# Tile sums of a mixture of experts, four to five slots later and in three pieces

### Which function is being tuned?

```python
x = layernorm(x + attention(x))
probs = softmax(x @ gate_w.T)
top_w, top_idx = top_k(probs, 8)
top_w = top_w / sum(top_w, axis=-1)
comb = sum(one_hot(top_idx, 32) * top_w)          # weight of each expert, per row
for gate_up_w_e, down_w_e, w_e in experts:
    g, u = split(x @ gate_up_w_e.T, 2)
    acc = acc + (u * silu(g) @ down_w_e.T) * w_e
out = layernorm(x + acc)
```

### What was edited?

The slots between which a group's tiles are spread move from 76–130, 132–170, 172–194 and 196–208 to 80–135, 136–175, 176–199 and 200–204. In its slot, `total` is called three times: the first addition comes between `lower` and `gated`, the second and third between `gated` and `times_up`, and the rest where the whole was. The loop's length becomes 204. A block's copy that VectorE makes before the first sum's slot (`y_on_vector`) follows the first number, so four more slots have it.

```diff
-TILES = [(SLOT0[g + 1] + 4, SLOT0[g + 2] + 2) for g in range(NG - 1)] + [(S + 4, S + 16)]
+TILES = [(SLOT0[g + 1] + 8, SLOT0[g + 2] + 7) for g in range(NG - 1)] + [(S + 8, S + 12)]
...
-            def total(q):
+            def total(q, part):
...
+                if part == 0:
+                    if q == 0:
+                        wait(dve, s_scat, 512 * NB)
+                    wait(dve, s_yg[q % NYG], 16 * TOPK * (q // NYG + 1))
+                    V.tensor_tensor(rows[:, 0:4, :], rows[:, 0:4, :], rows[:, 4:8, :], ALU.add).then_inc(s_cmb, 1)
+                elif part == 1:
+                    wait(dve, s_cmb, at + 1)
+                    V.tensor_tensor(rows[:, 0:2, :], rows[:, 0:2, :], rows[:, 2:4, :], ALU.add).then_inc(s_cmb, 1)
+                    wait(dve, s_cmb, at + 2)
+                    wait(dve, s_os[q % (2 * NT)], 16 * (q // (2 * NT)))
+                    V.tensor_tensor(a, rows[:, 0, :], rows[:, 1, :], ALU.add).then_inc(s_cmb, 1)
+                else:
...
                 odd_job(i, e, 0)
                 if 1 <= k <= S:
                     lower(k - 1)
+                for q in TILES_AT.get(k, ()):
+                    total(q, 0)
                 if k < S:
                     gated(k)
+                for q in TILES_AT.get(k, ()):
+                    total(q, 1)
                 odd_job(i, e, 1)
                 if k < S:
                     times_up(k)
                 for q in TILES_AT.get(k, ()):
-                    total(q)
+                    total(q, 2)
                     if q >= NT:
                         last_norm(q - NT)
```

More of the change, by code:

```diff
@@ new lines, in total @@
+                if part == 0:
[10 more added lines that the diff above has]
+                else:
+                    wait(dve, s_cmb, at + 3)
+                    V.tensor_tensor(a, a, rcb[:, :], ALU.mult).then_inc(s_cmb, 1)
+                    wait(dve, s_cmb, at + 4)
+                    wait(dve, s_x1r[r], 16 * (q // 2 + 1))
+                    V.tensor_tensor(a, a, x1r[:, r, :], ALU.add).then_inc(s_cmb, 1)
+                    wait(dve, s_cmb, at + 5)
+                    V.bn_stats(st2, a).then_inc(s_cmb, 1)
+                    wait(dve, s_cmb, at + 6)
+                    V.bn_aggr(lmv[:, q % (2 * NT), :], st2).then_inc(s_cmb, 1)
+                    if q % NT == NT - 1:
+                        half = q // NT % 2
+                        wait(dve, s_cmb, at + 7)
+                        wait(dve, s_rs2, q // NT)
+                        V.tensor_scalar(lve[:, half * NT:(half + 1) * NT], lmv[:, half * NT:(half + 1) * NT, 1], EPS, None,
+                                        ALU.add).then_inc(s_ve2, 1)
```

### Where does the old version spend its time?

The page is one execution under the profiler, slowest core; times in us unless marked ns, Lnnn a source line. Parts: engine busy times, 40 slices in busy tenths (PEclk is TensorE's granted clock), DMA queues, the critical chain, the costliest instruction groups (busy, mean ns, idle before and its releaser), DMA issues.

```text
span 2434.7 us, 57839 instructions
## 1 busy us (share of the span) xinstructions
PE 2024.7 (83%) x18031; PEld 1451.6 (60%) x18031; DVE 1641.3 (67%) x3492; ACT 1561.8 (64%) x3171; POOL 1125.8 (46%) x1110
## 2 busy tenths in 40 slices
PE   4888888888888888888779999998898997989780
PEld 3454544444544444445448788887787886778660
DVE  4677777777777677777635655655677775776673
ACT  2566665656645555555547677777787886878670
POOL 1005345543455345554353013002777757775775
PEclk7899999999989999989989999999899999999995
DMA  5456566656667666657847679888999998999893
GB/s 174 131 163 218 177 216 226 228 184 193 207 218 259 223 205 226 219 183 239 279 169 266 195 247 330 265 271 283 324 355 314 321 307 283 323 315 293 281 298 113
DMA packets 330817, 591.90 MB, mean 243 GB/s; under 512 B 47168, under 2 KB 168416, under 8 KB 328416
## 3 DMA queue, kind: packets, MB, share of 16 engines
q1 hardware_dynamic: 251232, 400.17, 50.6%
q0 software_dynamic: 53760, 159.45, 19.3%
q10 hardware_dynamic: 25536, 28.58, 3.6%
HBM read 326.68 MB, written 299.50 MB: 257 GB/s over the span
## 4 chain that ended last, share of the span: by engine, by line
PE 32%; POOL 18%; DVE 14%; issue 13%; DMA 11%; ACT 6%; SPq 4%; ACTq 1%; DVEq 1%; POOLq 0%
POOL stacks L759 16%; DMA qk_parts<-pbuf 4%; DVE mn L1484 3%; PE ps L876 3%; PE ps L935 3%; PE ps L1008 3%; PE ps L923 3%; PE ps L901 3%; PE ps L989 2%; PE ps L991 2%; PE ps L990 2%; DMA stacks<-qk_parts 2%; SPq L591 2%; PE ps L825 2%; ACT work L1143 2%
## 5 line engine op out<-in xcount | busy, mean ns | idle before, releaser
L1143 ACT ACTIVATE pT<-ps 128x1024 f16<-128x1024 f16 (+4 forms) x1408 | 825.5, 599 | 419.7 <-PE ps L925 287.4
L743 POOL DMA_INDIRECT x_sorted<-xhl,idx x512 | 532.4, 1040 | 415.2 <-DVE xhl L1555 263.7
L759 POOL DMA_INDIRECT stacks<-y_sorted,idx x512 | 522.7, 1021 | 396.7 <-DMA y_sorted<-work 196.3
L1484 DVE TENSOR_REDUCE mn<-ps 128x1 f32<-128x512 f32 (+3 forms) x704 | 416.0, 633 | 93.4 <-PE ps L903 89.0
L989 PE MATMUL ps<-pT,gu_hi 128*128 128x256 f16 x1536 | 425.4, 277 | 14.3 <-issue 7.9
L990 PE MATMUL ps<-pT,gu_hi 128*128 128x256 f16 x1536 | 424.8, 277 | 0.0
L991 PE MATMUL ps<-pT,gu_lo 128*128 128x256 f16 x1536 | 424.3, 276 | 0.0
L923 PE MATMUL ps<-stacks 99*128 99x512 bf16 (+3 forms) x1024 | 310.2, 317 | 67.1 <-ACT pT L1143 44.7
L901 PE MATMUL ps<-stacks 96*128 96x512 bf16 (+3 forms) x1024 | 290.8, 317 | 62.6 <-DMA stacks<-qk_parts 35.8
L1051 PE MATMUL ps<-dn,vx 128*128 x768 | 212.1, 276 | 80.6 <-DVE vx L1647 54.3
L925 PE MATMUL ps<-maskk,identb 128*128 128x128 bf16 x1024 | 232.9, 228 | 0.0
(11 more groups left out here) (229 smaller groups left out, 3634.0 us busy)
## 6 DMA issues: line engine op xcount, KB each, us to landing
y_sorted<-work SPq DMA_DIRECT2D x288, 256.0 KB
stacks<-qk_parts SPq DMA_DIRECT2D x128, 384.0 KB
x_sorted<-zeros_h SPq DMA_DIRECT2D x132, 288.0 KB
stacks<-x_sorted SPq DMA_DIRECT2D x88, 288.0 KB, 4.0
y_sorted<-yev SPq DMA_DIRECT2D x96, 256.0 KB
qk_parts<-pbuf SPq DMA_DIRECT2D x62, 384.0 KB
pT<-x_sorted SPq DMA_DIRECT2D x70, 288.0 KB
pbuf<-x_sorted SPq DMA_DIRECT2D x70, 288.0 KB, 5.3
```

The source lines that it names most:

```text
L743: pool.indirect_dma_start(xsort[g][:, :], bass.IndirectOffsetOnAxis(ap=at, axis=0), xhl_rows[:, t, :], None).then_inc(s_scat, 16)
L759: pool.indirect_dma_start(yg[:, r, k, :].bitcast(I32), None, ysort[g][:, :], bass.IndirectOffsetOnAxis(ap=at, axis=0)).then_inc(s_yg[r], 16)
L1143: return nc.scalar.activation(o, i, f, **k)
L1484: V.tensor_reduce(mn[:, tt, h0:h0 + nh], ps[:, odd_bank("max", at, m), 0:nh * n].rearrange("p (a n) -> p a n", a=nh), axis=AX.X, op=ALU.ma ...
```

### How long did it take before?

| what | us |
|---|---|
| time, median of 3 runs | 2444.79 (2440.87 to 2453.05) |
| the profiled execution's own time | 2436.65 |
| its span | 2434.7 |
| busy TensorE / VectorE / ScalarE / GpSimd | 2024.7 / 1641.3 / 1561.8 / 1125.8 |
| gathers, first start and last start | 1684.3 and 2422.4 |
| last matmuls of the gate, start | 2367.7 |

### What did the forecast say?

Gathers were to become the limit once GpSimd's group-end waits went: 36.0 us there plus some 5 us at the last group, of which 41 us about 30 were counted, giving 2415 us, range 2394 to 2440 us.

### Did it help?

The edit saved 1.6% of the run time.

| kernel | median us | range |
|---|---|---|
| before | 2445.86 | 2440.87 to 2453.05 (4 runs) |
| after | 2406.99 | 2406.52 to 2411.04 (4 runs) |

The change makes the kernel faster: the ratio of after to before is 0.9843, with a 95% interval of 0.9815 to 0.987, or 38.9 us of the medians. The profiled execution of after took 2411.04 us and spans 2409.2 us.

What follows compares the result with a forecast made beforehand.

Steps and rivals of the forecast that it cites:

- The limit: GpSimd's gathers bound the kernel once its waits at two group ends go, capping the gain there at 36.0 us.
- the predicted 41 us: GpSimd's 36.0 us at two group ends plus some 5 us at the last group, from a sum planned later.
- The term that was mis-sized: Beside the gathers, DMA engines 0.95 busy and closer slots bring later blocks and gathers; about 30 of 41 us counted.
- The reason that was wrong in part: Four more slots, some 20 us, exceed the longest wait of 8.7 us, so most of VectorE's 62.7 us should go.
- The split: In the expert slots, the sum in pieces keeps single blocks of VectorE work short; no separate size given.
- The other side: Later sums free the three gather buffers later; last gather some 15 us later, 2460 us; slower by over 0.5%: 0.07.

### Why was the prediction right, and which of its terms were not?

**The main cause** is where the sums of a group's last tiles were planned. VectorE works in program order, so an expert slot can't pass a sum whose gather has not landed. The old plan spread a group's sums up to the next group's first slot (the 28 tiles of the first group are gathered and summed beside the expert slots 72 to 127 of the second, and their sums stood in slots 76 to 128). So the last expert slots of a group had to wait until nearly the last gathers of the group before had landed, and GpSimd, which takes some 10.9 us for a tile (294.8 us for 27), could begin the next group only when those slots' blocks were stored. GpSimd therefore stood still at each of the three group ends: 17.77, 18.22 and 11.24 us, 47.2 us together. With the sums running on for five slots into the next group, the last sum that stands in the group's own slots (up to 127 in the first case) is that of tile 24 and not of tile 26. From that sum's start to the next group's first gather the time hardly changed: 23.6 us before (1983.39 to 2006.98 us), in which GpSimd was still gathering for 5.8 us and stood still for 17.8, and 23.4 us after (1985.03 to 2008.43 us), in which GpSimd was still working for 17.35 us and 6.05 are left. At the other two group ends nothing is left. With tile 27's sum alone moved by three slots, tile 26's stayed where it was, and so did the stop (24.3 us from its start, 19.75 of them idle).

Seven kernels show that this idle time is what the time follows, whatever else is done. The time from the first gather to the last is that of the profiled execution; less the idle time, it is 691 to 698 us in all seven:

| kernel | slots of the sums | sum | GpSimd idle at group ends, us | first to last gather, us | median, us |
|---|---|---|---|---|---|
| before | 76–130 and so on | whole | 47.2 | 738.1 | 2442 to 2446 |
| three pieces alone | 76–130 | pieces | 46.7 | 743.1 | 2441.6 |
| only each group's last sum 3 slots later | 76–130 | whole | 45.2 | 738.7 | 2441.7 |
| first slots alone later | 80–130 | pieces | 48.4 | 746.1 | 2449.0 |
| last slots alone later | 76–135 | whole | 10.8 | 703.9 | 2398 to 2409 |
| both later | 80–135 | whole | 0.9 | 697.7 | 2401.1 |
| the change | 80–135 | pieces | 6.1 | 700.3 | 2407.0 |

**What limits it.** It was said that the gathers become the limit once GpSimd no longer waits at the group ends, which caps the gain at 36.0 us there, with some 5 us more at the last group. The limit was right: 41 us of idle time went, and 37.8 us came out between the first and the last gather. That the predicted 41 us met the 41 that went is luck in part: at the first two group ends some 30 of the 36.0 us went, and at the last all of the 11.24 us, where 5 had been counted. That GpSimd's own issuing is the limit was shown by adding to it: one more operation of 1.05 us behind each of the 64 tiles' gathers, 67.2 us in all, made the kernel 58.9 us longer (2465.89 us). The Trainium skill ("Perfetto Trace Analysis", section "What 'DMA-bound' means") names the sequencer that issues as one of the places where a kernel is bound by DMA, seen as a track that is solid with DMA instructions; this case agrees, with a gather of 0.95 us in every 1.25 us on GpSimd's line.

**The term that was mis-sized.** Of the 41 us, 11 were taken off because the DMA engines were already 0.95 busy and closer slots should turn part of the gain into later blocks and later gathers. Only 3.4 us were lost, and not there: the DMA engines went to 0.97 and 0.98 busy and to 333 GB/s, tile 27 started 296.0 us behind tile 0 where it had been 294.8 us, and the issuing of all gathers took GpSimd 518.9 us where it had been 522.7 us; what GpSimd has more are 4.6 us of short waits for VectorE. Hence 2407.0 us and not 2415.

**The reason that was wrong in part.** The gain was put down to room: four more slots are some 20 us, more than the longest wait of 8.7 us, so VectorE's waits for gathers should go. They went (62.7 to 1.6 us), and so did 33.3 us of waits for GpSimd's roots that had not been counted. But room at a group's start does nothing: with the first slots alone moved the waits summed to 66.7 us, and the ratio was 1.0014. Nor is the size of those waits the gain: 62.7 + 33.3 = 96 us of VectorE's waits gave 38. VectorE also waits elsewhere in their place: for ScalarE 106.9 us beside the slots up to the last (1684 to 2345 us) where it had been 42.8 us (1684 to 2381 us). Its waits are no measure of the cost; here the cost is what they kept from GpSimd, the stores for which it stood still.

**The split.** It was said to keep single blocks of VectorE's work short. Alone it left the time where it was (ratio 1.0005, 0.9989 to 1.002), though TensorE's waits for VectorE's halves fell from 54.3 to 6.0 us: VectorE's waits for gathers rose from 62.7 to 97.0 us, and TensorE waited 42.1 us for ScalarE and 14.5 us for VectorE at other matmuls. The later slots without it took 2401.1 us, with it 2407.0 us; the two were timed in different sets of runs, and the ratios to before, 0.9822 (0.9803 to 0.9842) and 0.9843 (0.9815 to 0.987), overlap, so a cost of the split is not shown. The Trainium skill ("Perfetto Trace Analysis", section "Optimizing Scalar/DVE Operations") says that where these engines cause bubbles on others without being saturated, breaking up instructions may let work be done sooner. This case shows no gain from it: the bubbles moved to other matmuls, and GpSimd's stops at the group ends, which the time follows, stayed at 46.7 us.

**The other side**, 2460 us by buffers that are freed too late, did not come. After the change GpSimd waited for a sum to free a buffer for 0.96 us at most at any one place.

What stays open is why the 6.05 us at the first group's end are 0.91 us without the split, and through which of the engines' orders the 21 to 24 us from the last sum in a group's slots to the next group's first gather run: moving the one sum behind it left the first two stops at 19.75 and 17.67 us, so it isn't that sum with what stands behind it, but the parts were not separated further.

### What carries over to other kernels?

Where a paced producer (here GpSimd's gathers) and a pipeline in program order feed each other group by group, look first at the idle time of the producer at the borders: here that is what was won, and not the larger sum of waits on the engine that runs ahead of it. Plan the consumers of a group's last items past the border, far enough that the next group's inputs are finished while the producer still works on this one; where the first consumers stood brought nothing here. Before cutting operations into pieces to smooth an engine, see whether its holes set the time: here TensorE's only moved.

### What was not expected of the hardware?

GpSimd's gathers cost almost the same on its line in both kernels: a median of 0.953 us before and 0.957 us after, with 0.30 us ahead of most, while the DMA share beside them rose from 0.95 to 0.97 (and from 0.93 to 0.98 between 2010 and 2200 us). TensorE's mean granted clock (1.0 is the 2.4 GHz level, 0.5 the 1.2 GHz one) rose with the steadier work, from 0.95 to 0.99 between 1684 and 1900 us and from 0.96 to 1.00 between 2010 and 2200 us, with no operation of TensorE changed. With the sum in three pieces alone it stayed at 0.94 and 0.96, though TensorE's waits for VectorE's halves had gone there too (6.0 us).
